# VectorE normalises three quads ahead in place of two in the MLP of layers 0 to 2

**Profiler page.** One profiled execution on the slowest core, in us unless ns is written; L12 is line 12 of the kernel. 1 busy time (PEld: TensorE's weight loads), 2 busy tenths in 40 slices (PEclk: granted clock), 3 DMA queues, 4 the chain that ended last, 5 costly groups with the idle time before them and its releaser, 6 DMA issues.

```text
span 7767.2 us, 310302 instructions
## 1 busy us (share of the span) xinstructions
PE 7330.6 (94%) x109682; PEld 5706.9 (73%) x109682; DVE 6106.5 (79%) x18129; ACT 4892.0 (63%) x8745; POOL 5306.4 (68%) x6567
## 2 busy tenths in 40 slices
PE   7999999999899999999989999999998999999999
PEld 5777777777677777777767777777776777777777
DVE  7868778778786877867878687786787878778677
ACT  5747657467674755746767475674677747567467
POOL 6947657577894766757788475674778857567577
PEclk9999999999999999999999999999999999999999
DMA  2101101010110110101012011010101201011010
GB/s 69 40 6 34 46 18 33 6 43 10 31 46 23 34 44 20 33 5 45 7 34 61 8 34 41 24 33 6 45 3 37 58 11 33 13 27 31 10 43 25
DMA packets 310200, 227.63 MB, mean 29 GB/s; under 512 B 217471, under 2 KB 305858, under 8 KB 306730
## 3 DMA queue, kind: packets, MB, share of 16 engines
q1 hardware_dynamic: 308098, 216.88, 10.5%
q10 hardware_dynamic: 1670, 5.22, 0.2%
HBM read 117.62 MB, written 104.37 MB: 29 GB/s over the span
## 4 chain that ended last, share of the span: by engine, by line
POOL 35%; issue 26%; PE 23%; DVE 7%; POOLq 4%; DVEq 2%; ACT 1%; ACTq 0%
POOL S L683 17%; PE ps L1111 8%; PE ps L1084 8%; POOL G L673 7%; POOL xn L699 4%; POOL rstd L655 4%; DVE xn L1298 2%; DVE bst L1137 2%; PE ps L1098 2%; DVE x L1460 1%; PE ps L929 1%; DVEq L1298 1%; PE ps L961 1%; POOL mv L726 1%; DVE agg L1145 1%
## 5 line engine op out<-in xcount | busy, mean ns | idle before, releaser
L683 POOL TENSOR_TENSOR S<-S,mx 113x588 f32<-113x588 f32 (+1 forms) x2048 | 2057.3, 1008 | 901.1 <-DVE mx L1340 885.5
L806 ACT ACTIVATE S<-S 113x588 f32<-113x588 f32 (+1 forms) x2048 | 1246.3, 609 | 832.8 <-POOL S L683 817.4
L988 PE MATMUL ps<-turn,S 113*123 113x113 f32 (+2 forms) x8704 | 1331.0, 278 | 102.6 <-ACT PT L811 73.5
L1340 DVE TENSOR_REDUCE mx<-S 113x12 f32<-113x588 f32 (+1 forms) x2048 | 1359.6, 664 | 70.7
L811 ACT ACTIVATE PT<-ps 123x490 f32<-123x490 f32 (+1 forms) x2048 | 1049.1, 512 | 458.2 <-PE ps L988 440.3
L988 PEld LDWEIGHTS ps<-turn,S 113*123 113x123 f32 (+2 forms) x8704 | 925.7, 167 | 515.8 <-ACT PT L811 328.6
L1084 PEld LDWEIGHTS ps<-w,G 128*98 128x98 f32 x12288 | 1152.4, 168 | 159.5 <-issue 87.0
L1084 PE MATMUL ps<-w,G 128*98 128x96 f32 (+1 forms) x12288 | 1153.5, 250 | 0.0
L1111 PE MATMUL ps<-h,w 97*128 97x392 f32 x3072 | 1124.7, 503 | 9.1 <-ACT G L894 9.1
L1337 DVE TENSOR_TENSOR S<-ps,bias 113x588 f32<-113x588 f32 (+1 forms) x1536 | 964.9, 628 | 182.2 <-PE ps L977 130.7
L961 PEld LDWEIGHTS ps<-Va,PT 123*49 123x49 f32 (+1 forms) x18432 | 756.2, 125 | 327.0 <-ACT PT L811 256.9
(11 more groups left out here) (106 smaller groups left out, 12175.6 us busy)
## 6 DMA issues: line engine op xcount, KB each, us to landing
v_between<-Vd SPq DMA_DIRECT2D x384, 165.4 KB
Va<-v_between SPq DMA_DIRECT2D x768, 41.3 KB
Vb<-v_between SPq DMA_DIRECT2D x768, 27.6 KB
v_between<-Vd SPq DMA_DIRECT2D x128, 153.1 KB
Vl<-v_between SPq DMA_DIRECT2D x256, 76.6 KB
out_dram<-x SPq DMA_DIRECT2D x15, 1176.0 KB
x<-x_dram SPq DMA_DIRECT2D x14, 1176.0 KB
mask<-mask_dram SPq DMA_DIRECT2D x258, 37.5 KB
```

Of the source, the lines that this page charges most:

```text
L683: pool.tensor_tensor(v, v, m, ALU.subtract).then_inc(a_sub, 1)
L806: act.activation(S[:, p, 0:nh * N], S[:, p, 0:nh * N], ACT.Exp).then_inc(a_exp, 1)
L988: last = pe.transpose(ps[0:rows, PT_BANK, PAIR * b:PAIR * b + TOK], S[:, p, at:at + rows], turn[:, :])
L1340: dve.reduce_max(mx[:, s, 0:nh], S[:, s, 0:n].rearrange("p (h k) -> p h k", k=N), axis=AX.X).then_inc(a_mx, 1)
```

**Starting point.**

| | before |
|---|---|
| median of 3 runs | 7762.99 us |
| the profiled execution, its own time | 7769.24 us |
| its span in the trace | 7767.2 us |
| PE (TensorE matmul) busy | 7330.6 us, 94% |
| DVE (VectorE) busy | 6106.5 us, 79% |
| ACT (ScalarE) busy | 4892.0 us, 63% |
| POOL (GpSimd) busy | 5306.4 us, 68% |
| mean granted TensorE clock | 0.991 |

**Reference program.**

```python
x = x + o                                          # attention
h = _ln(x, norm2_w, norm2_b)                       # layer 0: mean and variance over the image
h = jax.nn.gelu(h @ fc1_w + fc1_b, approximate=False)   # layer 0: tanh form
h = h @ fc2_w + fc2_b
return x + h                                       # layer 3 has one more _ln before fc2
```

**Change tried.** In the MLP of layers 0 to 2 VectorE's step i writes xn4 of quad i+3 where it wrote that of quad i+2. The slot is now (s + 3) % 2 and not s, and the wait is for the transposes of quad i+1 and not of quad i. In the first step (-2) VectorE normalises quad 0 and then quad 1, since no step before it could. The buffers stay the same. On all engines the loop of the MLP ends before step 28 in every layer (it ended before step 30 in layers 0 to 2), and steps 28 and 29 are written out, so that step 29 can leave out a quad 32. In layer 3 it is ScalarE that normalises, as before.

```diff
-                rolled_steps(eng, base, mlp, NQ - 2 if l < LAYERS - 1 else NQ - 4)
+                rolled_steps(eng, base, mlp, NQ - 4)
+                for i in (NQ - 4, NQ - 3):
+                    of(mlp, i)
                 of_before, mlp_before = of, mlp
-            for i in (NQ - 4, NQ - 3):
-                of_before(mlp_before, i)
...
-                    if not last_layer and on(2):
-                        p = i + 2
-                        mwait(m_t, p - 2)
-                        for j in range(QUAD):
-                            last = normed(xn4[:, s, j, :], p.index * QUAD + j)
-                        last.then_inc(m_xn, 1)
+                    for d in (2, 3) if i.static and i.index == -2 else (3,):
+                        if not last_layer and on(d):
+                            p, at = i + d, (s + d) % 2
+                            mwait(m_t, p - 2)
+                            for j in range(QUAD):
+                                last = normed(xn4[:, at, j, :], p.index * QUAD + j)
+                            last.then_inc(m_xn, 1)
```

**Estimate beforehand.** TensorE was taken to set the pace in the MLP of layers 0 to 2, with waits for VectorE's normalised quads. Removing them gives 50 + 18 = 68 us, so 7763 - 70 = 7693 us, range 7670 to 7728 us.

**After the run.** About level: a run takes 0.43% less time than it did.

The changed kernel takes 7730.99 us (median of 6 runs, 7723.99 to 7737.87), the kernel before 7763.42 us beside it. The ratio is 0.9957, 95% interval 0.9947 to 0.9967: 32.4 us faster. The forecast was 70 us, 7693 us, with a range of 7670 to 7728 us.

The account below looks back on a forecast made before the run.

Parts of the forecast that it names:

- TensorE waits for the normalisation in every second step, and the change takes that wait away: MLP loop, layers 0 to 2: removing the wait gains about 0.45 us per pair (0.33 in layer 0), 68 us in all.
- The new wait, for the transposes of quad i+1, costs nothing: MLP loop: those transposes start TensorE's step, while VectorE reaches the wait only after the statistics; no cost.
- VectorE needs 8.83 us for two steps and so just keeps up with 8.92: Layer 1 loop: VectorE, idle 0.66 of 9.49 us, needs about 8.83 us against two wait-free steps' 8.92.
- Little happens at the seams: At the seams: one more VectorE normalisation before the last attention steps, one less at the end; little effect expected.
- its way to the other side: VectorE becomes the limit, some 3 us per each of 12 phases, GpSimd overlap eats loop gain; about 7790 us; slower: 0.05.

**What held of the forecast, and what failed.**

A seam is here the place where the MLP of one of the layers 0 to 2 ends and the attention of the next layer begins; there are 12. Quads are counted from 0 to 31 in each MLP, and stretches of it are measured from the Gelu of one quad to that of another, summed over the 12 MLPs.

- *TensorE waits for the normalisation in every second step, and the change takes that wait away.* The mechanism was right, its size was not. TensorE's idle time between quads 4 and 28 fell from 62.9 to 15.1 us, two steps in layer 1 take 8.84 us in place of 9.49, and the MLPs up to quad 28 gained 72.8 us. That this is so near to the 70 us of the forecast is luck, for two errors met. The forecast put two steps at a gain of the wait alone, 0.45 us (0.33 us in layer 0), though by its own rows two steps without a wait are 0.57 us shorter than the two measured. With GpSimd's bias add made to follow the normalisation again, quads 4 to 28 took 92.5 us less than before, 0.64 us for each of 144 pairs of steps; with the change as it was 25.7 us of that were missing.
- *The new wait, for the transposes of quad i+1, costs nothing.* Right. In the loop of layer 1 TensorE began these transposes at 960.61 and VectorE its normalisation at 964.80. VectorE's recorded idle time before its normalisations is 150.5 us in the whole span, of which 23.4 us are put down to the transposes; before the change it was 151.4 us.
- *VectorE needs 8.83 us for two steps and so just keeps up with 8.92.* This step failed. It took VectorE's work as it was and moved it. But moving the normalisation freed GpSimd's bias add, which had waited for it (184.5 us of such waits in the span before, none after). The add now starts beside the last of four normalisations in most pairs of steps (141 times in the span, 20 before), and that one takes 1.07 us in place of 0.33. VectorE needs 9.32 us for two steps in layer 1, against TensorE's 8.84. With the bias add made to follow the normalisation again the kernel took 7662.9 us, 68 us less than with the change as it is and 103 us less than before, and VectorE waited for TensorE again.
- *Little happens at the seams.* This failed too, and holds the larger part of what is missing. The lead of one quad hides a slower VectorE for a while; at the end of the phase its lateness is collected at once, over GpSimd's program order: statistics of quad 28, rstd of quad 28, normalisation of quad 0 of the next layer, TensorE. TensorE's wait grew from 18.6 to 39.9 us over 12 seams, 21.3 us. After each of these waits the granted clock fell to its lower level, for 58.0 us in all where it had been 3.4; half of the 54.6 us more is 27 us. From quad 28 to quad 31 the MLPs took 34.1 us longer than before. With the standing still filled, and the transposes no earlier, 21.2 us of the 34.1 went away: that part was the clock. The other 12.9 us are the longer wait, less what the last quads themselves gained. The forecast had a line for this as its way to the other side (VectorE as the limit, overlap with GpSimd), but took it for unlikely and did not ask which waits of GpSimd the change would remove.
- *No term for the clock.* With three dummy matmuls put into each of the 12 waits, and nothing else changed, the kernel took 7695.8 us, 35 us less, with no half-clock stretch at any of these seams. Half of the 58.0 us at the seams is 29 us; the run had some 17 us less of low clock elsewhere too. So the fall of the clock costs about as much as the whole measured gain.

The main cause of the measured outcome: taking TensorE's wait away is worth 103 us where nothing collides, and a collision that the change itself made took 68 us of it. GpSimd's bias add, no longer held by the normalisation, lengthened one normalisation from 0.33 to 1.07 us in most pairs of steps. That kept 27 us of the gain from the MLPs up to quad 28 and 38 us from quad 28 to quad 31: VectorE was 1.6 to 2.0 us later at each seam than before, TensorE's wait there grew from about 1.5 to 3.3 us, and behind it the clock fell. Undoing the overlap alone brought the normalisations back from 611 to 531 us, the wait to 1.7 us, the half-clock stretches at the seams from 58.0 to 6.8 us and the kernel to 7662.9 us. That the steps 28 and 29 are written out is not a cause: alone it measured 7765.0 against 7765.9 us.

**What to carry to other kernels.**

When a wait is removed, ask who else was being paced by the same event, and what will run beside what once it is free: here one engine's bias add, in step with a normalisation by accident, turned into a collision that cost 84 us of a nearly full engine. A deeper lead does not make a slow engine faster, it moves most of the bill to the end of the phase, so look for the first wait after the loop. And a wait of TensorE that grows can cost its length and then more again in clock: short idle can be filled with dummy matmuls where the wait itself can't be removed.

**What the runs showed of the hardware.**

- **A normalisation and a GpSimd add, and who blocks whom.** A VectorE tensor_scalar of 98 x 96 in fp32, from SBUF to SBUF, takes 0.33 us alone. In the changed kernel 141 of them took 0.84 to 1.16 us beside GpSimd's tensor_tensor of 98 x 384 and ended 0.06 to 0.07 us after it. In 62 of these the record of GpSimd's instruction starts first, in 2 both start together, and in 77 VectorE's starts first, but by 0.025 us at the most, save one of 0.105 us (975.15 against 975.26). In 24 others VectorE's record starts 0.107 to 0.214 us ahead of the add; all of these took 0.33 us, and where the lead was under 0.12 us it was the add that grew, from 1.00 to 1.07 or 1.08 us:

```profile
957.20 0.33 DVE L1298 TENSOR_SCALAR xn<-x,mv,rstd 98x96 f32 x1
957.30 1.07 POOL L748 TENSOR_TENSOR x<-x,c 98x384 f32 x1
```

  The Trainium skill (SBUF — State Buffer, Who interferes with whom) says that such a VectorE instruction in its two-port mode and a GpSimd one exclude each other, and that the one issued first has the ports while the other blocks. The trace agrees in both, with 1.07 us against 0.33 on one side and 1.07 against 1.00 on the other; only for starts within 0.1 us of each other do the starts in the records not tell which was first. The GpSimd power function on 98 x 4 (L655, 1.0 us long) slowed none: in the kernel before 1084 normalisations overlap it and the longest took 0.36 us.
- **The clock after a wait.** With TensorE busy at 2.4 GHz on either side, waits of at most 0.86 us (the rest filled with matmuls) were followed by a half-clock stretch in 0 of 12 seams; waits of 1.2 to 2.1 us in 1, 2, 1 and 3 of 12 (the kernel before, the bias add moved, GpSimd's order changed, the steps written out); waits of 3.17 to 3.46 us in 12 of 12. The Trainium skill (TensorE: Matmul & The Clock Gate, HAM oscillation — how this bites in real kernels) describes waits that throttle the array again so that the next work starts cold, at the price of half the throttled time. The runs agree: 74.8 us less at the low clock gave 35 us.
